# Hidden tiles of the second token group ahead of the first product, and another order of the first loads

**Trace summary.** How to read it: one execution, slowest core, us unless ns; L and a number is a source line. 1 busy time by engine, 2 the same in 40 slices (tenths; PEclk the granted TensorE clock), 3 DMA queues, 4 the chain that set the end, 5 groups by cost and what they waited for, 6 DMA issues and landing times.

```text
span 988.6 us, 12942 instructions
## 1 busy us (share of the span) xinstructions
PE 956.5 (97%) x4516; PEld 448.2 (45%) x4516; DVE 763.4 (77%) x1035; ACT 392.0 (40%) x636; POOL 418.9 (42%) x369
## 2 busy tenths in 40 slices
PE   3699989999999999999999999999999999999998
PEld 3474434444444444444444444444444444444443
DVE  4667779697887869788787969878796978879556
ACT  1446344343343434434344344433343443433331
POOL 3456666163443617244351725344261634426000
PEclk9999999999999999999999999999999999999999
DMA  7400101001110100101010010111011011100003
GB/s 221 70 15 12 12 12 23 12 12 17 18 12 12 24 12 12 23 12 12 12 23 13 15 20 12 12 17 18 12 19 17 12 13 23 13 0 1 1 35 137
DMA packets 143361, 23.94 MB, mean 24 GB/s; under 512 B 138624, under 2 KB 138624, under 8 KB 143296
## 3 DMA queue, kind: packets, MB, share of 16 engines
q1 hardware_dynamic: 142160, 21.87, 12.7%
q10 hardware_dynamic: 752, 0.85, 0.3%
q0 software_dynamic: 384, 0.39, 0.1%
HBM read 18.89 MB, written 4.19 MB: 23 GB/s over the span
## 4 chain that ended last, share of the span: by engine, by line
PE 96%; SPq 1%; DVE 1%; ACT 1%; issue 1%; DMA 0%; DVEq 0%; ACTq 0%
PE bank L1044 31%; PE bank L1045 31%; PE bank L1046 31%; PE bank L1035 3%; SPq L286 0%; DMA split<-L_cond_weights 0%; ACT hidden L502 0%; DVE hidden L818 0%; SPq L306 0%; SPq L299 0%; SPq L307 0%; DVE w_col L760 0%; SPq L301 0%; DVE h_full L810 0%; DVE h_max L765 0%
## 5 line engine op out<-in xcount | busy, mean ns | idle before, releaser
L1044 PE MATMUL bank<-hidden,w_hi 128*128 128x512 f16 x888 | 338.8, 382 | 9.4 <-DVE hidden L818 6.5
L1045 PE MATMUL bank<-hidden,w_hi 128*128 128x512 f16 x888 | 338.6, 381 | 0.0
L1046 PE MATMUL bank<-hidden,w_lo 128*128 128x512 f16 x888 | 338.3, 381 | 0.0
L850 DVE SCALAR_TENSOR_TENSOR acc<-bank,down_unit,acc 128x512 f32<-128x512 f32 x256 | 189.4, 740 | 91.1 <-PE bank L1046 91.1
L1044 PE MATMUL bank<-w_down,split 128*128 128x512 f16 x512 | 194.0, 379 | 0.0
L1045 PE MATMUL bank<-w_down,split 128*128 128x512 f16 x512 | 194.0, 379 | 0.0
L1046 PE MATMUL bank<-w_down,split 128*128 128x512 f16 x512 | 194.0, 379 | 0.0
L364 POOL TENSOR_TENSOR w_row<-codes,scale_now 128x512 f32<-128x512 f16 x92 | 110.6, 1222 | 98.3 <-DVE scale_now L734 98.3
L550 ACT ACTIVATE part<-bank 128x512 f32<-128x512 f32 x180 | 103.5, 592 | 109.5 <-PE bank L1046 109.2
L1044 PEld LDWEIGHTS bank<-hidden,w_hi 128*128 128x128 f16 x888 | 87.3, 98 | 115.5 <-issue 8.5
L1046 PEld LDWEIGHTS bank<-hidden,w_lo 128*128 128x128 f16 x888 | 87.4, 98 | 106.2 <-issue 2.5
(11 more groups left out here) (94 smaller groups left out, 841.4 us busy)
## 6 DMA issues: line engine op xcount, KB each, us to landing
packed<-L_ffn_gate_W_packed SPq DMA_DIRECT2D x64, 64.0 KB
acc<-x SPq DMA_DIRECT2D x8, 512.0 KB, 5.9
packed<-L_ffn_up_W_packed SPq DMA_DIRECT2D x64, 64.0 KB, 2.0
packed<-L_ffn_down_W_packed SPq DMA_DIRECT2D x64, 64.0 KB, 2.3
out<-acc SPq DMA_DIRECT2D x16, 256.0 KB, 2.0
scales<-L_ffn_gate_scales SPq DMA_DIRECT2D x64, 4.0 KB
scales<-L_ffn_up_scales SPq DMA_DIRECT2D x64, 4.0 KB, 2.0
scales<-L_ffn_down_scales SPq DMA_DIRECT2D x64, 4.0 KB, 2.2
```

Of the source, the lines that this page charges most:

```text
L850: nc.vector.scalar_tensor_tensor(tile, down_bank(k), down_unit[:, u % 2:u % 2 + 1], tile, ALU.mult, ALU.add).then_inc(acc_done, 1)
L1044: nc.tensor.matmul(ps, a_hi, b_hi, start=(opens and n == 0), stop=False, skip_group_check=True)
L1045: nc.tensor.matmul(ps, a_hi, b_lo, start=False, stop=False, skip_group_check=True)
L1046: made = nc.tensor.matmul(ps, a_lo, b_hi_for_lo, start=False, stop=(n == len(terms) - 1), skip_group_check=True)
```

**Timings so far.**

| what | value |
|---|---|
| time, median of 3 runs (lowest to highest) | 988.11 us (987.86 to 989.65) |
| the profiled execution's own time | 990.4 us |
| its span | 988.6 us |
| TensorE matmul busy | 956.5 us, 97% |
| VectorE (DVE) busy | 763.4 us, 77% |
| ScalarE (ACT) busy | 392.0 us, 40% |
| GpSimd (POOL) busy | 418.9 us, 42% |
| TensorE's share of the chain that ended last | 96% |

**Task.**

```
w      = cond_weights[conditions]                  # 32 samples choose among 200 matrices, 64 x 64
hidden = einsum('bct,bcd->bdt', x, w)              # x: 32 x 64 x 512, float32
xt     = hidden.reshape(2048, 512)
Wg, Wu, Wd = dequant_nvfp4(packed words, scales)   # Wg, Wu: 4096 x 512; Wd: 512 x 4096
inter  = gelu_tanh(xt @ Wg.T) * (xt @ Wu.T)
out    = x + (inter @ Wd.T).reshape(32, 64, 512)
```

**Change tried.** Three of the second group's four tile pairs are computed ahead of the first product, on the PSUM banks of the first group's pairs; the fourth follows the first product. The maxima of the scales are turned and spread between hidden tiles. The sync queue loads a single row of the condition numbers, then x, then the scales, which stood on ACT's queue, and only then the packed words; all eight directly loaded condition matrices are issued by ACT. GpSimd issues its twelve gathers in one go. The copies and maxima of the second group on ACT and DVE, and the differences of its quadrants, move accordingly.

```diff
-FIRST_ORDER = ((GATE, C11), "h0", (GATE, C21), "h2", (UP, C11), "h4", (UP, C21), "h6", (GATE, C12), (GATE, C22),
-               "turn", (UP, C12), "spread", (UP, C22))
+FIRST_ORDER = ((GATE, C11), "last tiles", (GATE, C21), (UP, C11), (UP, C21), "turn", (GATE, C12), "spread",
+               (GATE, C22), (UP, C12), (UP, C22))
...
-H_ORDER = (4, 5, 6, 7, 0, 1, 2, 3)
+H_ORDER = (4, 5, 0, 1, 6, 7, 2, 3)
...
-        def half_bank(j, n, b):
-
-            return bank[:, (6 if j else 2 * n) + b, :].rearrange("p (k i d) -> p k i d", k=KC, i=2)
+        def half_bank(n, b):
+
+            return bank[:, 2 * n + b, :].rearrange("p (k i d) -> p k i d", k=KC, i=2)
...
-            sp.dma_start(who[:, :], itok.rearrange("(o b) -> o b", o=1).to_broadcast([P, B])
-                         ).then_inc(who_loaded, 16)
+            sp.dma_start(who_first[:, :], itok.rearrange("(o b) -> o b", o=1)).then_inc(who_first_loaded, 16)
             def load(i, kind):
...
+            for k in (2, 0, 3, 1):
+                load_x(nc.sync, k)
+            for kind, scale in enumerate((gate_s, up_s, down_s)):
+                sp.dma_start(all_scales[:, kind, 0:SCALES],
+                             scale.rearrange("(p n) k -> p (n k)", p=P)).then_inc(scales_loaded, 16)
+            load_x(nc.sync, 4)
+            load_x(nc.sync, 5)
             load_packed(nc.sync, 0, GATE)
-            for k in (2, 3, 0, 1):
-                load_x(nc.sync, k)
-            sp.wait_ge(who_held, 1)
-            for b in range(8, 12):
-                load_mix(sp, nc.sync, b)
+            load_x(nc.sync, 6)
             load_packed(nc.sync, 0, UP)
-            for k in range(TILES // 2, TT // 2):
-                load_x(nc.sync, k)
+            load_x(nc.sync, 7)
             load_packed(nc.sync, 0, DOWN)
...
-            for t in range(4):
-                gather(t, mix_gathered[t // 2])
-            for t in range(4):
-                gather(TILES + t, mix_gathered[2])
+            for t in (0, 1, 2, 3) + tuple(range(TILES, TT)):
+                gather(t, mix_gathered[t])
             weights_lo(0, GATE)
-            for t in range(4, TILES):
-                gather(TILES + t, mix_gathered[2])
             weights_lo(0, UP)
...
-            for kind, scale in enumerate((gate_s, up_s, down_s)):
-                act.dma_start(all_scales[:, kind, 0:SCALES],
-                              scale.rearrange("(p n) k -> p (n k)", p=P)).then_inc(scales_loaded, 16)
+            act.dma_start(who[:, :], itok.rearrange("(o b) -> o b", o=1).to_broadcast([P, B])
...
-            act.wait_ge(who_held, 1)
-            for b in range(12, 16):
+            act.wait_ge(who_first_held, 1)
+            for b in range(8, 16):
                 load_mix(act, nc.scalar, b)
             act.wait_ge(identity_made, 1)
             nc.scalar.activation(warm[:, :], ones[:, :], ACT.Gelu_apprx_tanh)
             keep_half(0, 0, 0)
             keep_half(0, 0, 1)
-            weights_hi(0, GATE, 1)
             keep_half(0, 1, 0)
             keep_half(0, 1, 1)
-            weights_hi(0, GATE, 2)
+            weights_hi(0, GATE, 1)
             keep_half(0, 2, 0)
             keep_half(0, 2, 1)
+            weights_hi(0, GATE, 2)
             keep_half(0, 3, 0)
             keep_half(0, 3, 1)
             weights_hi(0, UP, 1)
-            weights_hi(0, UP, 2)
+            keep_half(1, 0, 0)
+            keep_half(1, 0, 1)
             act.wait_ge(h_factor_done, 1)
             hidden_hi(0, B11)
             hidden_hi(0, B21)
+            keep_half(1, 1, 0)
+            keep_half(1, 1, 1)
+            weights_hi(0, UP, 2)
             for which in (B12, B22):
                 rescale(0, which)
                 hidden_hi(0, which)
+            keep_half(1, 2, 0)
+            keep_half(1, 2, 1)
             act.wait_ge(units_ready, 1)
             gelu(0, C11)
-            keep_half(1, 0, 0)
-            keep_half(1, 0, 1)
             rescale(0, B11)
             rescale(0, B21)
-            keep_half(1, 1, 0)
-            keep_half(1, 1, 1)
+            keep_half(1, 3, 0)
+            keep_half(1, 3, 1)
             down_hi(0, 0)
             down_hi(0, 1)
             gelu(0, C21)
-            keep_half(1, 2, 0)
-            keep_half(1, 2, 1)
             inter_hi(0, C11)
             hidden_hi(0, T1)
             hidden_hi(0, T2)
-            keep_half(1, 3, 0)
-            keep_half(1, 3, 1)
             hidden_hi(0, T3)
             hidden_hi(0, T4)
...
+                gelu(u, C11)
                 if u == 2:
-                    for which in (T1, T2, T3, T4):
-                        hidden_hi(1, which)
-                gelu(u, C11)
+                    hidden_hi(1, T1)
                 if more and not even:
                     weights_hi(i, UP, 1)
                 keep_product(u, 6, GATE)
                 keep_product(u, 6, UP)
                 inter_hi(u, C11)
+                if u == 2:
+                    hidden_hi(1, T2)
...
                 gelu(u, C22)
+                if u == 2:
+                    hidden_hi(1, T3)
                 inter_hi(u, C22)
                 gelu(u, C21)
+                if u == 2:
+                    hidden_hi(1, T4)
...
         def _(dve):
+            dve.wait_ge(who_first_loaded, 16)
+            nc.vector.tensor_scalar(held_first[:, :], who_first[:, :], 0.0, float(SAMPLES - 1), ALU.max,
+                                    ALU.min).then_inc(who_first_held, 1)
...
-            shift(0, GATE, 0)
+            largest_h(0, 0)
             dve.wait_ge(w_max_turned, 1)
             nc.vector.tensor_reduce(w_largest[:, :], rows_ps[0:3], AX.X, ALU.max).then_inc(w_largest_done, 1)
             dve.wait_ge(w_largest_done, 1)
             nc.vector.tensor_scalar(w_diagonal[:, :], identity[0:3, 0:3], w_largest[:, :], None,
                                     ALU.mult).then_inc(w_diagonal_done, 1)
+            shift(0, GATE, 0)
             shift(0, GATE, 1)
             mask(0, GATE)
             dve.wait_ge(w_top_done, 1)
...
             scale_units(0, GATE)
             scale(0, GATE, 0)
             turn(0, GATE, 0)
+            largest_h(0, 1)
             scale(0, GATE, 1)
             turn(0, GATE, 1)
-            largest_h(0, 0)
             shift(0, UP, 0)
             shift(0, UP, 1)
-            largest_h(0, 1)
             mask(0, UP)
             scale_units(0, UP)
             largest_h(0, 2)
...
             turn(0, UP, 0)
             h_across(0)
             scale(0, UP, 1)
+            largest_h(1, 0)
             h_units(0)
             turn(0, UP, 1)
             hidden_lo(0, B11)
...
             scale_units(0, DOWN)
             shift(1, GATE, 0)
             shift(1, GATE, 1)
-            largest_h(1, 0)
+            largest_h(1, 1)
             turn(0, DOWN, 0)
             turn(0, DOWN, 1)
             mask(1, GATE)
             scale_units(1, GATE)
-            largest_h(1, 1)
-            inter(0, C11)
-            differences(0)
-            inter_lo(0, C11)
             largest_h(1, 2)
-            inter(0, C21)
             largest_h(1, 3)
             most_h(1)
+            inter(0, C11)
+            differences(0, (T1, T2))
+            inter_lo(0, C11)
+            differences(0, (T3, T4))
+            inter(0, C21)
             inter_lo(0, C21)
             turn(1, GATE, 0)
             h_across(1)
...
             mask(1, DOWN)
             scale_units(1, DOWN)
             add_down(0, 5)
+            differences(1, (T1, T2))
             add_down(0, 6)
             inter(1, C12)
             turn(1, DOWN, 0)
             inter_lo(1, C12)
+            differences(1, (T3, T4))
             add_down(0, 7)
             turn(1, DOWN, 1)
             inter(1, C22)
...
                 add_down(u - 1, 0)
-                if u == 2:
-                    differences(1)
                 if more and even:
                     shift(i, GATE, 0)
...
-            def hidden_pair(j, n, t):
+            def hidden_tile(j, n, t, i):
-                    for i in range(2):
-                        for b in range(2):
-                            side, tile = slice(b * C, (b + 1) * C), j * TILES + t + i
-                            made = nc.tensor.matmul(
-                                half_bank(j, n, b)[:, kc, i],
-                                acc[side, tile, :].rearrange("p (m k) -> p k m", k=KC)[:, kc],
-                                mix[side, tile, :], start=True, stop=True)
-                            if kc == KC - 1 and i == 1:
-                                made.then_inc(h_ready, 1)
+                    for b in range(2):
+                        side, tile = slice(b * C, (b + 1) * C), j * TILES + t + i
+                        made = nc.tensor.matmul(
+                            half_bank(n, b)[:, kc, i],
+                            acc[side, tile, :].rearrange("p (m k) -> p k m", k=KC)[:, kc],
+                            mix[side, tile, :], start=True, stop=True)
+                        if kc == KC - 1 and i == 1:
```

(74 more changed lines are left out.)

**After the run.** Change in run time: -0.7%.

The changed kernel took 982.34 us (981.75 to 985.18), beside 989.93 us for the kernel before on the same chip. The ratio is 0.993 (95% interval 0.9913 to 0.9946), so it is 0.7% faster, about 7 us; the forecast was some 17 us. The profiled span fell from 988.6 to 979.9 us.

A forecast was written before the change was run, and what follows sets the result against it. TensorE was taken as bound by what reaches it, then by itself; 6, 11.7 and up to 3.8 us won make 21.5 us, less 4 to 5 us in new waits, leaving about 17 us: 970.5 us, between 964 and 979 us.

The forecast's parts named there:

- 21.5 us won: Up to unit 2: earlier first product 6 us, three moved tile pairs 11.7 us, faster first matmuls up to 3.8 us.
- 11.7 us as forecast: Behind the first product: three tile pairs of 3.9 us move into the 10.8 us in which TensorE idled.
- 4 to 5 us as given back in new waits: Later stretch, arriving some 20 us sooner: VectorE and GpSimd, nearly fully busy from 70 to 80 us, cause new waits.
- The first product at 37.5 us: Start of kernel: x and condition matrices load earlier, so the first product starts at 37.5 instead of 43.50 us, 6 us won.
- begin its tiles where forecast: Start of kernel: TensorE should begin the first group's hidden tiles at some 10 to 11 us instead of 17.44 us.
- Up to 3.8 us comes back: First 18 matmuls after TensorE's idle time: 0.22 us instead of 0.43 us each once that idle time is gone.
- The 2.9 us wait for ACT's copies at unit 2, counted as unchanged: TensorE at unit 2: the wait may go or grow, so no gain or loss was counted.

**Why the prediction was wrong.**

The direction was right and the size was not: 970.5 us was forecast, 982.34 us measured. (The forecast's own terms, 21.5 us won less 4 to 5 us, give 970.6 to 971.6 us.)

**The main cause: a new wait of 8.1 us took back most of what moving the tiles won.** Three tile pairs of 3.9 us left the stretch behind the first product, 11.7 us as forecast. But TensorE's work in that stretch had covered a chain on VectorE. When TensorE's third product is done, VectorE combines it, forms the first group's differences, splits and transposes, and only then runs an instruction of 0.24 us on the second group's maximum. TensorE needs its result for the spread, a small matmul that brings that maximum to all partitions. From the end of the third product, VectorE's chain took 16.3 us in the kernel before (63.02 to 79.35 us) and 13.6 us in the changed one (55.80 to 69.37 us). TensorE had 18.7 us of its own work up to the spread before, and 5.7 us after. So it idled for 8.1 us and then ran its next matmuls at 0.43 us instead of 0.22 us, some 1.6 us more. Of the 13 us of cover that went, 7.8 us are two of the three tile pairs. The other 5.2 us are two products, which the change itself had put behind the spread instead of ahead of it.

The input of that short instruction had been ready since 58.6 us; it stood in VectorE's program order behind two differences, a product, a split and a transpose. With the spread put back behind the two products on TensorE alone, the kernel took 977.2 us and the wait was 3.0 us; with that one instruction ahead of the last two differences on VectorE alone, it took 977.73 us and no wait at the spread was left. With the tiles back behind the first product, and the spread and the second group's maxima back with them, it took 985.8 us. So the move as it stands is worth 3.4 us, and with the spread left in its old place some 9 us (977.2 against 985.8 us).

**"4 to 5 us as given back in new waits" was the term that failed most.** It was named and mis-sized: one wait and the slow matmuls behind it cost 9.7 us. The forecast took it from the busy shares of VectorE and GpSimd, 9.15 and 9.50 of 10 us, and so from how much work there was. What had to be read was which instruction TensorE would wait for next and what stood ahead of it on its engine. In the kernel before, that instruction also stood behind the differences and ran at 79.12 us, 0.15 us after its input; TensorE came to the spread at 81.6 us, so only 2.2 us of cover could go before a wait began.

**A part of that wait was VectorE running beside GpSimd.** The last two differences took 3.15 us each, beside GpSimd's work on the first ones, and the two before them 1.22 us. With GpSimd made to wait for all four, they took 1.22 us, the wait at the spread fell from 8.1 to 4.5 us, and the kernel took 978.82 us. In the kernel before, three of the four took 1.66 to 1.96 us, under cover. In the forecast it had no term.

**The first product at 37.5 us was not to be had.** The forecast let TensorE begin its tiles some 7 us sooner and counted 6 us of that as won at the first product, which came at 43.50 us before. TensorE did begin its tiles where forecast, at 10.45 us instead of 17.44 us. But the 128 matmuls of the first group (15.2 us) and the three pairs (11.7 us) follow on the same engine: 10.45 + 15.2 + 11.7 is 37.4 us with no pause, and the turns and spreads between them (some 2 us) and a wait of 1.9 us for the first group's maximum were left out. The first product came at 42.04 us, as soon as TensorE was through: 1.5 us won instead of 6 us. The two gains had been counted as if the tiles needed no time ahead of the first product. Nor was there much room below: with the tiles put back the first product started at 40.91 us, after a wait of 6.5 us for VectorE's operands. The trace of that run suggests why: the gate words, now behind x and the scales, were first worked on at 19.39 us (at 10.13 us in the kernel before), and VectorE was then busy for 17.84 of the 20 us up to 40 us. No run tested this by itself.

**The loads were worth more than that 1.5 us suggests.** With the loads of before and the tiles ahead, TensorE started at 16.71 us, the first product came at 46.54 us, and the kernel took 988.91 us, 6.6 us more than the changed one. Against the kernel before on the same chip (990.2 us), that is 1.3 us won; with the new loads and the tiles put back it is 4.4 us, and with both it is 7.6 us, some 2 us more than the two singly. So they help each other: the early loads make room for the tiles.

**"Up to 3.8 us comes back" from the slow matmuls:** the forecast expected the first 18 matmuls, at 0.43 us each, to run at 0.22 us once TensorE no longer idled ahead of them. About half of it came, 1.8 us (the first two products took 8.9 us before, 7.1 us after), and 1.6 us of it was lost again behind the new wait.

**The 2.9 us wait for ACT's copies at unit 2, counted as unchanged, went.** The second group's differences on VectorE and the high parts that ACT makes of them had stood in one block ahead of those copies; with that block put back alone the wait was 2.9 us again. That run took 983.01 us, 0.7 us more than the changed kernel and within the scatter of both, so in time the gain is not shown. In the kernel before, seven matmuls behind this wait ran at 0.43 us as well, 1.4 us, which the changed kernel does not have.

In sum, from the profiles: 1.5 (first product) + 11.7 (three pairs) + 1.8 (slow matmuls ahead) + 2.4 (unit 2's 2.9 us less two small new waits) + 1.4 (slow matmuls behind that wait) less 8.1 (the wait at the spread) less 1.6 (slow matmuls behind the spread) is 9.1 us, against 8.7 us between the spans.

**What to carry to other kernels.**

Work that is moved out of an engine's stretch takes its cover along: before counting it as won, follow the next few things that this engine waits for, see what stands ahead of each on its own engine's program order, and compare the time of that chain with the time of the work that is left beside it. A short instruction on which another engine depends belongs right behind its input, not behind work that nobody waits for. And a start time for an engine needs the sum of all that the same engine does before it.

**What the runs showed of the hardware.**

VectorE's subtraction of two SBUF tensors (128 x 1024 float32) took 1.22 us alone and 3.15 us beside GpSimd's subtractions of the same size. These took 2.12 us (the middle of four) when VectorE's differences were done first, and 2.89 us when they ran beside them. The Trainium skill, in "SBUF — State Buffer", section "Who interferes with whom", says that a VectorE instruction with two SBUF inputs contends with a GpSimd instruction that reads SBUF; the trace agrees, 3.15 against 1.22 us.

TensorE's hidden tiles, float32 matmuls of 64 x 64, ran from 10.45 to 42.04 us with 1.9 us of waiting, and yet the first product began at 0.43 us for 512 columns, the pace of the lower of the two clock levels (512 columns at 1.2 GHz are 0.43 us), and went over to 0.22 us within it. In five kernels that are alike up to that point, 8, 17, 5, 7 and 7 matmuls ahead of the spread ran at the slow step, so that some 2 us of difference between single executions lie in this alone. Waits were not always followed by it either: behind the 2.9 us wait at unit 2 seven matmuls ran slow in the kernel before, and none in the run that brought this wait back. The granted clock in the windows does not show the slow step at the same place: it read 1.00 from 40 to 50 us in the changed kernel, where eight matmuls ran slow, and 0.81 and 0.85 in the two windows from 60 to 80 us. What kept the first products slow was not tested.
